# Layer 2 of a four-layer graph network: four score strips in four half-filled PSUM banks

## The edit

Banks 0 to 3 become one tile of 2048 columns. The four score strips of a graph go one into each of the four banks, into its first 256 columns, with no wait between them, and VectorE's masking add reads all four halves. The transposed weights move to banks 4 and 5. The projections of v, k and q, and the transposed output, share bank 7; the product with the values, the transposed x and the output projection share bank 6 (other banks at the edges of the layer). The order of TensorE's step changes: scores, then the projections, the product with the values, the transposes of the weights, the transposes of the result. The values are copied by ScalarE instead of VectorE, and ScalarE's copies change their order. The mask of adj == 0 is made in layer 1, after the row maximum, not in layer 0. Layer 3 gets three waits to match. A branch for other inputs, which isn't taken here, loads adj once more.

```diff
@@ -98,7 +97,9 @@
                 sems[name] = ctx.enter_context(nc.semaphore(name))
             return sems[name]
 
-        pair = [ctx.enter_context(nc.psum_tensor(f"pair{i}", [128, 1024], F32)) for i in range(4)]
+        quad = ctx.enter_context(nc.psum_tensor("quad", [128, 2048], F32))
+        pair = [quad[:, i * 1024:i * 1024 + 1024] for i in range(2)]
+        pair += [ctx.enter_context(nc.psum_tensor(f"pair{i}", [128, 1024], F32))[:] for i in range(2, 4)]
...
         def early(t):
-            return bank[5] if t < 0 else bank[6]
+            return bank[3] if t < 0 else bank[6]
+
+        def proj(t):
+            return bank[0] if t < 0 else bank[6]
+
+        def out_bank(b):
+            return bank[6] if b < BATCHES - 2 else bank[4]
 
 
...
 
             def layer2(t):
-                b, j = (t - 1) // G, (t - 1) % G
-                if j == 0 and real(b + 1):
+                b, j = t // G, t % G
+                if j == 1 and real(b + 1):
                     act.wait_ge(sem("L2_xT_mm"), b + 2)
                     need(act, sem("L2_v_mm"), b)
-                    nc.scalar.copy(xT[(b + 1) % 2][:], bank[4]).then_inc(sem("L2_xT"), 1)
-                if j == 1 and real(b + 1):
+                    nc.scalar.copy(xT[(b + 1) % 2][:], proj(t - 1)).then_inc(sem("L2_xT"), 1)
+                if j == 1 and real(b):
+                    act.wait_ge(sem("L2_v_mm"), b + 1)
+                    need(act, sem("L2_pv_mm"), G * (b - 1))
+                    nc.scalar.copy(vx[b % 2][:].rearrange("p (a c) -> p a c", c=HP)[:, :, 0:HD],
+                                   v3(bank[7], G * HEADS)).then_inc(sem("L2_v"), 1)
+                if j == 2 and real(b + 1):
                     act.wait_ge(sem("L2_k_mm"), b + 2)
-                    need(act, sem("L2_s_mm"), 2 * G * b)
+                    need(act, sem("L2_s_mm"), G * b)
                     if b == -1:
                         act.wait_ge(sem("kmask_set"), 2)
+                        act.wait_ge(sem("mask2_made"), BATCHES)
                     k = kk[(b + 1) % 2].rearrange("p (g e n) -> p e g n", g=G, e=2)
                     for e in range(2):
-                        last = nc.scalar.activation(k[:, e], v3(bank[5], G), ACT.Identity, bias=bk2[:, e:e + 1],
+                        last = nc.scalar.activation(k[:, e], v3(bank[7], G), ACT.Identity, bias=bk2[:, e:e + 1],
                                                     scale=evenodd[:, e:e + 1])
                     last.then_inc(sem("L2_k"), 1)
-                if j == 2 and real(b + 1):
+                if j == 3 and real(b + 1):
                     act.wait_ge(sem("L2_q_mm"), b + 2)
...
@@ -800,8 +815,6 @@
                     need(dve, sem("L0_z_mm"), b - 1)
                     nc.vector.tensor_scalar(loopm[s][:], adj_of(b), 1.0, None, ALU.is_equal)
                     nc.vector.tensor_scalar(mask1[:, bass.ts(b, W)], adj_of(b), 0.0, MASKED, ALU.is_le, ALU.mult)
-                    nc.vector.tensor_scalar(mask2[:, bass.ts(b, W)], adj_of(b), 0.0, MASKED, ALU.is_equal, ALU.mult)
-
                     dve.wait_ge(sem("L0_gate"), b + 1)
                     for i in range(2):
                         last = nc.vector.tensor_tensor(v3(vals[s][:, cols(i, 2 * D)], 2), v3(bank[1 + 3 * s + i], 4)[:, 0:4:2, :],
...
                     nc.vector.tensor_reduce(nm1[s][:], v3(lk[s], G), AX.X, ALU.max, negate=True).then_inc(sem("L1_max"), 1)
+                    nc.vector.tensor_scalar(mask2[:, bass.ts(b, W)], adj_of(b), 0.0, MASKED, ALU.is_equal, ALU.mult)\
+                      .then_inc(sem("mask2_made"), 1)
 
             def layer2(t):
-                b, j = (t - 1) // G, (t - 1) % G
-                g = t - 5
-                o = bank[7][:, 0:2 * N].rearrange("p (h c) -> p h c", h=HEADS)
+                b, j = t // G, t % G
+                if graph(t):
+                    p = P2[t % 3].rearrange("p (s e n) -> p s e n", s=4, e=2)
+                    s = quad[:].rearrange("p (s e n) -> p s e n", s=4, e=4)[:, :, 0:2]
+                    dve.wait_ge(sem("L2_s_mm"), t + 1)
+                    need(dve, sem("L2_pT_mm"), t - 2)
+                    nc.vector.tensor_tensor(p, s, mask2[:, cols(t)].unsqueeze(1).unsqueeze(1).broadcast_to([128, 4, 2, N]), ALU.add)\
+                      .then_inc(sem("L2_masked"), 1)
+                if j == 2 and real(b - 3):
+                    stats_done(dve, 2, (b - 3) % 2)
+                if graph(t):
+                    dve.wait_ge(sem("L2_masked"), t + 1)
+                    need(dve, sem("L2_less_max"), t - 1)
+                    nc.vector.tensor_reduce(nmx2[t % 2][:], v3(P2[t % 3], HEADS), AX.X, ALU.max, negate=True)\
+                      .then_inc(sem("L2_max"), 1)
+                g = t - 4
                 if graph(g):
+                    o = bank[7][:, 0:2 * N].rearrange("p (h c) -> p h c", h=HEADS)
                     dve.wait_ge(sem("L2_out_mm"), g + 1)
                     nc.vector.reciprocal(rd3[g % 2][:], o[:, :, HD]).then_inc(sem("L2_rden"), 1)
-                if j == 0 and real(b):
-                    dve.wait_ge(sem("L2_v_mm"), b + 1)
-                    need(dve, sem("L2_pv_mm"), G * (b - 1))
-                    nc.vector.tensor_copy(vx[b % 2][:].rearrange("p (a c) -> p a c", c=HP)[:, :, 0:HD],
-                                          v3(bank[5], G * HEADS)).then_inc(sem("L2_v"), 1)
-                if j == 1 and real(b - 2):
-                    dve.wait_ge(sem("L2_onT_mm"), b - 1)
-                    need(dve, sem("L2_o_mm"), b - 2)
-                    nc.vector.tensor_copy(onT, bank[4]).then_inc(sem("L2_onT"), 1)
-                if j == 3 and real(b - 2):
-                    dve.wait_ge(sem("L2_o_mm"), b - 1)
-                    y_slot_free(dve, 2, b - 2)
-                    nc.vector.tensor_tensor(yb[b % 2][:], bank[4], x_of(b - 2), ALU.add).then_inc(sem("L2_y_done"), 1)
-                if graph(g):
                     if g % G == 0:
                         need(dve, sem("L2_onT_mm"), g // G - 1)
                     dve.wait_ge(sem("L2_rden"), g + 1)
                     nc.vector.tensor_tensor(v3(on[g // G % 2][:, cols(g % G)], HEADS), o[:, :, 0:HD],
                                             rd3[g % 2][:].unsqueeze(2).broadcast_to([128, HEADS, HD]), ALU.mult)\
                       .then_inc(sem("L2_on"), 1)
-                if graph(t):
-                    dve.wait_ge(sem("L2_s_mm"), 2 * (t + 1))
-                    need(dve, sem("L2_pT_mm"), t - 2)
-                    nc.vector.tensor_tensor(v3(P2[t % 3], HEADS), v3(pair[0][:], HEADS),
-                                            mask2[:, cols(t)].unsqueeze(1).broadcast_to([128, HEADS, N]), ALU.add)\
-                      .then_inc(sem("L2_masked"), 1)
-                if t % G == 2 and real(t // G - 3):
-                    stats_done(dve, 2, (t // G - 3) % 2)
-                if graph(t):
-                    dve.wait_ge(sem("L2_masked"), t + 1)
-                    need(dve, sem("L2_less_max"), t - 1)
-                    nc.vector.tensor_reduce(nmx2[t % 2][:], v3(P2[t % 3], HEADS), AX.X, ALU.max, negate=True)\
-                      .then_inc(sem("L2_max"), 1)
-                b = t // G - 3
-                if real(b):
-                    if t % G < 2:
-                        stats_nodes(dve, 2, b, b % 2, (2 * (t % G), 2 * (t % G) + 1))
+                if j < 2 and real(b - 3):
+                    stats_nodes(dve, 2, b - 3, (b - 3) % 2, (2 * j, 2 * j + 1))
+                last = b - 2 == BATCHES - 1
+                if j == (0 if last else 2) and real(b - 2):
+                    dve.wait_ge(sem("L2_onT_mm"), b - 1)
+                    need(dve, sem("L2_o_mm"), b - 2)
+                    nc.vector.tensor_copy(onT, out_bank(b - 2)).then_inc(sem("L2_onT"), 1)
+                if j == (1 if last else 3) and real(b - 2):
+                    dve.wait_ge(sem("L2_o_mm"), b - 1)
+                    y_slot_free(dve, 2, b - 2)
+                    nc.vector.tensor_tensor(yb[b % 2][:], out_bank(b - 2), x_of(b - 2), ALU.add).then_inc(sem("L2_y_done"), 1)
 
...
 
+            def back(b):
+                if b < BATCHES - 2:
+                    need(pe, sem("L2_oT"), G * (b + 2))
+                else:
+                    pe.wait_ge(sem("L2_pT"), GRAPHS)
+                    need(pe, sem("L2_y_done"), b)
+                pe.wait_ge(sem("L2_on"), G * (b + 1))
+                transposes(out_bank(b), on[b % 2], G).then_inc(sem("L2_onT_mm"), 1)
+
+            def project_out(b):
+                pe.wait_ge(sem("L2_onT"), b + 1)
+                if b == 0:
+                    pe.wait_ge(sem("bo_set"), 8)
+                mm(out_bank(b), ones[:], bo3[:], start=True, stop=False)
+                for g in range(G):
+                    last = mm(out_bank(b)[:, cols(g)], onT[:, cols(g)], oT_w[:], start=False, stop=g == G - 1)
+                last.then_inc(sem("L2_o_mm"), 1)
+
             def layer2(t):
                 b, j = t // G, t % G
                 s = b % 2
-
```

(136 more changed lines are left out.)

5 lines of the change are left out of this document (2 added, 3 removed).

## The program it belongs to

```python
def _L2_gnn_ref(x, adjacency, Wq, bq, Wk, bk, Wv, bv, Wo, bo):   # 8 heads of 16
    q = heads(x @ Wq.T + bq); k = heads(x @ Wk.T + bk); v = heads(x @ Wv.T + bv)
    scores = jnp.einsum('bhnd,bhmd->bhnm', q, k) / math.sqrt(D)
    scores = jnp.where(adjacency[:, None, :, :] == 0, -jnp.inf, scores)
    w = jax.nn.softmax(scores, axis=-1)
    out = jnp.einsum('bhnm,bhmd->bhnd', w, v).transpose(0, 2, 1, 3).reshape(b, n, e)
    return out @ Wo.T + bo
x = _layernorm(x + _L0_gnn_ref(x, nodemask, adj, ...))   # gated relational convolution
x = _layernorm(x + _L1_gnn_ref(x, adj, ...))             # one-head graph attention, elu
x = _layernorm(x + _L2_gnn_ref(x, adj, ...))             # the layer above
x = _layernorm(x + _L3_gnn_ref(x, adj, ...))             # 8-head graph attention, mask adj == 0
```

## Where the time went without the edit

| | before |
|---|---|
| time, three runs | 802.0 us median (802.0, 802.37, 793.09) |
| the profiled execution's own time, and its span | 794.29 us, 792.5 us |
| busy in the span: PE, PEld, DVE | 706.9 (89%), 524.9 (66%), 614.9 (78%) |
| busy in the span: ACT, POOL | 540.0 (68%), 449.6 (57%) |

### Profiler output for the unedited kernel

The page is one execution under the profiler, slowest core; times in us unless marked ns, Lnnn a source line. Parts: engine busy times, 40 slices in busy tenths (PEclk is TensorE's granted clock), DMA queues, the critical chain, the costliest instruction groups (busy, mean ns, idle before and its releaser), DMA issues.

```text
span 792.5 us, 17776 instructions
## 1 busy us (share of the span) xinstructions
PE 706.9 (89%) x6465; PEld 524.9 (66%) x6525; DVE 614.9 (78%) x1578; ACT 540.0 (68%) x933; POOL 449.6 (57%) x486
## 2 busy tenths in 40 slices
PE   3899599999678999999999999889999999999982
PEld 2777377777545666666666666667777777777761
DVE  3799648888846777878787878788888888888882
ACT  0545267777727666766666666558989898988882
POOL 5377403443334445665655566556666777677776
PEclk9999899999959999999999999999999999999997
DMA  8900000000000000000000000000000000000001
GB/s 239 247 2 1 1 1 1 2 1 2 1 0 1 2 1 2 1 2 2 1 2 1 2 1 2 2 2 1 15 15 14 15 29 15 14 16 19 24 14 41
DMA packets 28888, 14.94 MB, mean 19 GB/s; under 512 B 1920, under 2 KB 28800, under 8 KB 28800
## 3 DMA queue, kind: packets, MB, share of 16 engines
q1 hardware_dynamic: 25344, 12.59, 5.8%
q10 hardware_dynamic: 3456, 1.20, 0.7%
HBM read 9.59 MB, written 4.19 MB: 17 GB/s over the span
## 4 chain that ended last, share of the span: by engine, by line
PE 48%; issue 22%; POOL 12%; DVE 9%; POOLq 6%; ACT 2%; DVEq 0%; ACTq 0%
PE pair L954 18%; PE pair L1030 10%; POOL X L503 8%; POOLq L498 6%; PE pair L1055 4%; PE pair L1117 3%; DVE arena L932 2%; DVE nmx L938 2%; PE pair L1107 2%; PE pair L1093 2%; PE pair L1072 2%; PE pair L1104 2%; PE pair L1077 2%; PE pair L1086 2%; PE pair L1147 1%
## 5 line engine op out<-in xcount | busy, mean ns | idle before, releaser
L585 POOL TENSOR_TENSOR arena<-arena,nmx 128x1024 f32<-128x1024 f32 x64 | 121.4, 1897 | 116.2 <-DVE nmx L896 116.2
L599 POOL TENSOR_TENSOR arena<-arena,nmx 128x1024 f32<-128x1024 f32 x64 | 121.4, 1897 | 75.3 <-DVE nmx L938 75.1
L954 PE MATMUL pair<-identf,arena 128*128 128x128 f32 x1088 | 149.5, 279 | 2.5 <-ACT arena L732 2.1
L954 PEld LDWEIGHTS pair<-identf,arena 128*128 128x128 f32 x1088 | 117.5, 141 | 43.1 <-issue 38.9
L497 POOL TENSOR_TENSOR ln<-ln,neghalf 128x4 f32<-128x4 f32 x64 | 66.3, 1036 | 134.9 <-DVE ln L537 134.9
L503 POOL TENSOR_SCALAR X<-yb,ln 128x128 f32<-128x128 f32 x256 | 112.6, 453 | 11.9 <-issue 11.9
L888 DVE TENSOR_TENSOR arena<-pair,mask 128x1024 f32<-128x1024 f32 x64 | 78.4, 1225 | 51.8 <-PE pair L1030 51.7
L728 ACT COPY arena<-pair 128x1024 f32<-128x1024 f32 x64 | 64.8, 1012 | 74.0 <-PE pair L954 74.0
L1030 PE MATMUL pair<-arena,hg 32*128 32x256 f32 x512 | 91.1, 432 | 3.5 <-DVE arena L888 2.4
L757 ACT ACTIVATE arena<-pair 128x1024 f32<-128x1024 f32 x64 | 66.2, 1034 | 30.6 <-PE pair L1107 30.6
L896 DVE TENSOR_REDUCE nmx<-arena 128x8 f32<-128x1024 f32 x64 | 78.0, 1219 | 1.8
(11 more groups left out here) (169 smaller groups left out, 1405.0 us busy)
## 6 DMA issues: line engine op xcount, KB each, us to landing
X<-in_x SPq DMA_DIRECT2D x16, 256.0 KB, 6.0
arena<-in_adj SPq DMA_DIRECT2D x16, 256.0 KB, 6.2
out<-X SPq DMA_DIRECT2D x16, 256.0 KB, 2.3
nat_all<-in_L_gnn_W ACTq DMA_DIRECT2D x2, 64.0 KB, 4.5
w<-in_L_gnn_W ACTq DMA_DIRECT2D x2, 64.0 KB, 5.1
nat_all<-in_L_gnn_W_loop ACTq DMA_DIRECT2D x1, 64.0 KB, 2.7
nat_all<-in_L_gnn_Wg_loop ACTq DMA_DIRECT2D x1, 64.0 KB, 3.4
hg_bias<-in_L_gnn_b_loop ACTq DMA_DIRECT2D x1, 64.0 KB, 5.0
```

The costliest lines, as they stand in the source:

```text
L585: nc.gpsimd.tensor_tensor(v3(P2[t % 3], HEADS), v3(P2[t % 3], HEADS), nmx2[t % 2][:].unsqueeze(2).broadcast_to([128, HEADS, N]), ALU.add)\
L599: nc.gpsimd.tensor_tensor(v3(p, HEADS), v3(p, HEADS), nmx2[(t - 1) % 2][:].unsqueeze(2).broadcast_to([128, HEADS, N]), ALU.add)\
L954: last = nc.tensor.transpose(dst[:, cols(i)], src[:, cols(i)], identf[:])
```

## Forecast, written ahead of the run

The prediction took TensorE to bound layer 2 and summed 802 - 26 (scores) + 5 (hand-overs) - 5 (mask out of layer 0) + 2 (mask in layer 1) = 778 us. A 793.09 us run drew this to 775 us, range 763 to 792.

## On the chip

Run time went down by 3.5%.

The kernel takes 769.64 us after the change (median of 4 runs, 769.41 to 769.91) against 797.55 us before (4 runs, 792.96 to 802.37). The ratio is 0.9654, with a 95% interval of 0.9614 to 0.9693: faster by over 2%. The profiled execution has a span of 767.7 us in place of 792.5 us, so 24.8 us are gone between the two traces, and those are what follows. The median moved by 3.1 us more because two of the four runs of before were near 802 us; in 13 later runs the kernel before has a median of 795.07 us (793.05 to 802.46), so the gain is nearer 25 than 28 us.

The account below looks back on a forecast made before the run.

Parts of the forecast that it names:

- TensorE bounds layer 2: Layer 2: TensorE is busy 49.90 of 50 us, against 40.28 for VectorE and 33.14 for ScalarE.
- One group of 0.85 us in place of 1.26, 26 us in all: Layer 2's scores: four strips in four banks form one group, saving 0.41 us per graph, 26 us over 64 graphs.
- VectorE and the hand-overs of banks 6 and 7 take back 5 us: Layer 2: VectorE's need of about 3.4 us per step and shared-bank waits return 0.08 us per graph, 5 us.
- The mask leaves layer 0, 5 us, and costs layer 1 2 us: Layer 0 saves 0.34 us of gapless VectorE times 16 batches, 5 us; layer 1 is charged 2 us.
- The sum: Whole kernel: 802 - 26 + 5 - 5 + 2 = 778 us, before a 793.09 us run drew it to 775.
- The strips hardly overlap: Rival, layer 2's scores: four strips hardly overlap more than two; part of the 815 us case, slower by over 2% at 0.05.
- 1 us returns in three of four steps: Same rival, layer 2: shared banks chain TensorE to ScalarE's copies of 0.6 to 1.5 us, returning about 1 us; 815 us.

## Afterwards

### Why the prediction was right, and where its terms were off

**The main cause.** Layer 2 was bound by TensorE, and the change lets the four score strips of a graph run side by side on the four row groups of its array. Eight score matmuls now hold TensorE for 0.65 us, where before two groups of four held it for 0.63 us each. With the strips put on two row groups, and banks, counts and semaphores as in the change, they held it for 1.06 us, and 20 of the 26 us that layer 2's loop had gained were lost again (span 789.6 us against 767.7 after and 792.5 before). The other 6 us belong to the rest of the change, which no run took apart. With a wait between the pairs they held it for 1.40 us and the time was 812.38 us.

The Trainium skill, TensorEngine Tiling (Array Packing), Key Properties, says that different tiles of the array can load weights and multiply in parallel, and its Gotcha 1 (PSUM Pressure) that different row tiles can't use one bank at the same time. The first agrees with 0.65 us for eight against 1.06 us on two row groups; the wait of the kernel before, between strips of different rows in the same two banks, keeps to the second, and no run here put two strips at once into one bank.

**Step by step.** The forecast was 775 us, from 763 to 792, and 769.64 us was measured.

- "TensorE bounds layer 2": right. Its load was 48.70 of 50 us after (49.90 before) while the period of four graphs fell from 17.51 to 15.81 us. Taking 0.53 us per graph off VectorE changed the loop by 0.3 us, and putting 0.41 us per graph on TensorE, with two row groups, lengthened it by 0.31 us per graph.
- "One group of 0.85 us in place of 1.26, 26 us in all": right in mechanism, the term mis-sized. The group takes 0.65 us, and the term is 0.61 x 64 = 39 us. The forecast stretched the group by the stagger between strips, 0.22 us for two more, where 0.02 us was measured. The run with two row groups bears on what the 0.63 us of a four-matmul group are: a second strip on each row group costs 0.41 us more. By this estimate the 0.63 us are the 0.41 us of one strip's own two matmuls plus about 0.2 us that the group pays once, and strips on other row groups add nearly nothing.
- "VectorE and the hand-overs of banks 6 and 7 take back 5 us": the sign was right, the term mis-sized, and VectorE's load was the wrong half of it. It was 13 us in place of 5: TensorE starts late four times in a period, by 0.83 us in all or 13 us for 16 periods, each time behind a read of bank 6 or 7. With three of these copies made shorter the loop fell by 5.5 us and those starts came 0.66 us earlier in a period, with a new one of 0.25 us behind them. With the row maximum taken over half of the heads VectorE's load fell from 44.04 to 38.63 of 50 us, and the late starts stayed. The same page of the Trainium skill warns, under PSUM Bottleneck, that the copies out of PSUM may bound the kernel once tiling has sped up TensorE; here TensorE still bounds the loop, and the reads take back a part of the gain by their latency at a shared bank, with both copying engines under nine tenths busy (44.04 and 37.96 of 50 us).
- "The mask leaves layer 0, 5 us, and costs layer 1 2 us": the first right, 4.4 us. The second was too high. With the mask put back in layer 0, layer 1 was no faster (146.5 us against 146.4), and the time rose to 774.20 us.
- The sum had no term for the passage from layer 2 to layer 3, and this was the step that was missing. It grew from 19.3 to 25.7 us, and it took 25.2 to 27.2 us in each of the five runs with a variant of the new kernel, so this is no scatter. Some 2 us of the growth are work that now stands in this stage: a third group of eight transposes, and the last batch's output projection, which before lay behind layer 3's first scores. There are no scores left here to fill the waits for bank hand-overs: TensorE idles 5.5 us in this passage, against 3.3 us before. After the first of these gaps its granted clock averages 0.58 over 5 us, where the same eight matmuls take 1.91 and not 1.05 us. These parts are read from the traces; no run changed one of them alone.

The errors cancel, and that is luck: 13 us more from the scores, 2 us less for the mask in layer 1 and 1.5 us less before layer 2, against 8 us more for hand-overs and 6.4 us for the passage, which no term covered, and 1.2 us of scatter at the end. The terms add up to 24 us saved, and the two traces differ by 24.8. The sum from 802 us was 778, and a single run of 793 us before the change drew the forecast down to 775. The 8 us between that sum and the 769.64 measured are nearly all the starting point of 802 us, where the profiled run of the kernel before took 794.29. "The strips hardly overlap" and "1 us returns in three of four steps" was the rival, with 815 us; strips on row groups of their own do overlap, and only 0.83 us returns in four steps together.

### What to carry to other kernels

When matmuls use only 32 rows of the array, put all four row groups in flight at once, each into a bank of its own even if half of each bank stays empty: here the third and fourth strip were almost free (0.65 us against 0.63). Price what this costs elsewhere by the banks that lose their sole user: list each matmul that must wait for a copy out of a shared bank, and put enough other matmuls between. Look also at the edges of a loop, where that filling work has run out, and at operations on an engine without gaps that can be moved into a stage where it has some, as with the mask.

### What the runs showed of the hardware

- Score matmuls of 32 rows and 256 columns in float32 (two per strip): 4 on two row groups 0.63 us, 8 on four row groups 0.65 us, 8 on two row groups 1.06 us, from start to next start. The third and fourth row group cost 0.02 us together, where 0.22 was forecast.
- Waiting for a pair of strips before the next pair costs 0.14 us beyond the two groups when nothing else stands between (1.40 us against 2 x 0.63).
- VectorE's masking add over four half-filled banks takes as long as over two full ones: a median of 1214 to 1225 ns in the runs with the new layout, 1225 ns before.
